# Scores, projections and convolution of a windowed-attention kernel in the four 64x64 quarters of TensorE

**Profile.** One profiled execution on the slowest core, in us unless ns is written; L12 is line 12 of the kernel. 1 busy time (PEld: TensorE's weight loads), 2 busy tenths in 40 slices (PEclk: granted clock), 3 DMA queues, 4 the chain that ended last, 5 costly groups with the idle time before them and its releaser, 6 DMA issues.

```text
span 4643.0 us, 102715 instructions
## 1 busy us (share of the span) xinstructions
PE 3993.1 (86%) x29839; PEld 2663.6 (57%) x29839; DVE 2963.4 (64%) x7301; ACT 2361.2 (51%) x4528; POOL 2687.3 (58%) x3113
## 2 busy tenths in 40 slices
PE   0889999899998999989999899997179999999996
PEld 0657667576675766757657576574045555555553
DVE  2656657466574665746657566574168888888885
ACT  0454545545455454554545545454047666666664
POOL 1345545455454554545545555455547777777777
PEclk9999999999999999999999999998579999999998
DMA  9200101101011110110101101010022222222221
GB/s 284 57 23 17 38 16 41 32 23 38 16 41 30 24 38 16 41 32 22 38 16 41 32 22 38 16 41 16 16 65 76 73 75 74 75 74 76 74 66 29
DMA packets 358574, 215.85 MB, mean 46 GB/s; under 512 B 230355, under 2 KB 332232, under 8 KB 358138
## 3 DMA queue, kind: packets, MB, share of 16 engines
q1 hardware_dynamic: 265498, 125.82, 10.9%
q0 software_dynamic: 63744, 53.26, 4.0%
q10 hardware_dynamic: 28896, 31.20, 2.1%
HBM read 91.70 MB, written 89.99 MB: 39 GB/s over the span
## 4 chain that ended last, share of the span: by engine, by line
PE 37%; issue 18%; DVE 13%; POOL 12%; DMA 10%; ACT 4%; ACTq 2%; DVEq 2%; POOLq 1%; SPq 0%
DMA out_y<-orow,ids 8%; PE banks L1754 4%; POOL rows_scratch L691 4%; POOL k_heads L660 3%; PE banks L1574 3%; POOL v_heads L671 3%; PE banks L1498 3%; DVE weighed L1412 2%; PE banks L1528 2%; PE banks L1560 2%; POOL out_y L747 2%; ACTq L762 2%; PE banks L1538 2%; PE banks L1563 2%; PE banks L1601 2%
## 5 line engine op out<-in xcount | busy, mean ns | idle before, releaser
L691 POOL DMA_INDIRECT rows_scratch<-rows,pos_u x1096 | 1073.2, 979 | 897.6 <-DVEq L1302 481.3
L747 POOL DMA_INDIRECT out_y<-orow,ids x896 | 938.0, 1047 | 327.8 <-issue 243.3
L660 POOL TENSOR_SCALAR k_heads<-k_sb,const 128x392 f32<-128x392 f32 x516 | 310.4, 614 | 634.1 <-ACT k_sb L791 548.7
L952 ACT ACTIVATE g<-banks,bst 128x512 f32<-128x512 f32 x896 | 566.1, 685 | 195.5 <-PE banks L1830 195.3
L1498 PE MATMUL banks<-k_heads,q_diag 128*128 128x196 f32 x2048 | 473.5, 355 | 122.2 <-POOL k_heads L660 81.0
L797 ACT ACTIVATE probs<-probs 128x392 f32<-128x392 f32 x512 | 274.1, 536 | 587.7 <-DVE probs L1059 585.9
L1830 PE MATMUL banks<-xs,wst 128*128 128x512 f32 x1792 | 472.5, 406 | 76.5 <-DVE bst L1376 70.0
L1841 PE MATMUL banks<-g,w2st 128*64 128x512 f32 x1792 | 435.6, 607 | 0.0
L1498 PEld LDWEIGHTS banks<-k_heads,q_diag 128*128 128x128 f32 x2048 | 335.2, 195 | 155.4 <-DVE probs L1059 80.5
L1830 PEld LDWEIGHTS banks<-xs,wst 128*128 128x128 f32 x1792 | 320.2, 188 | 171.7 <-issue 108.2
L1055 DVE TENSOR_REDUCE mx<-banks 128x8 f32<-128x392 f32 x512 | 286.6, 560 | 106.4 <-PE banks L1498 66.6
(11 more groups left out here) (237 smaller groups left out, 7536.0 us busy)
## 6 DMA issues: line engine op xcount, KB each, us to landing
v_all<-v_tok SPq DMA_DIRECT2D x516, 64.0 KB, 2.1
rows_scratch<-pad ACTq DMA_DIRECT2D x14, 2176.0 KB, 20.4
rl<-rows_scratch SPq DMA_DIRECT2D x224, 136.0 KB, 2.1
w2st<-in_W2pair SPq DMA_DIRECT2D x224, 128.0 KB
x_in<-in_x SPq DMA_DIRECT2D x272, 98.0 KB
rows_scratch<-rows,pos_u POOLq DMA_INDIRECT x1096, 2.2
out_y<-orow,ids POOLq DMA_INDIRECT x896
w2st<-in_b2pair SPq DMA_DIRECT2D x224, 0.5 KB
```

The lines of the kernel that those rows point to most:

```text
L660: last = nc.gpsimd.tensor_scalar(k_heads[:, c % 2, :, h, :], k_sb[:, 0], headmask[:, h:h + 1], 1.0, ALU.mult, ALU.mult)
L691: nc.gpsimd.indirect_dma_start(rows_dram, bass.IndirectOffsetOnAxis(ap=pos_u[:, col:col + 1], axis=0), rows[:, col, :], None, bounds_check ...
L747: nc.gpsimd.indirect_dma_start(out_rows, bass.IndirectOffsetOnAxis(ap=ids[:, k % 4, r:r + 1], axis=0), orow[:, k % 4, r, :], None, bounds_ ...
L952: nc.scalar.activation(g[:, k % 2, j, :], bank(j), ACT.Gelu, bias=bst[:, k % 2, j % 2, j // 2:j // 2 + 1]).then_inc(g_done.h, 1)
```

**Starting point.**

- median of 3 runs: 4631.27 us (4630.66 to 4634.67)
- the profiled execution's own time: 4644.79 us
- its span: 4643.0 us
- TensorE busy: 3993.1 us (86%)
- its weight loads: 2663.6 us (57%)
- VectorE busy: 2963.4 us (64%)
- ScalarE busy: 2361.2 us (51%)
- GpSimd busy: 2687.3 us (58%)
- granted TensorE clock, mean: 0.956

**Task.**

```python
qkv = xw.reshape(b, hw, C) @ qkv_w.T + qkv_b          # b = 2048 windows, hw = 49, C = 64
v = ALPHA * v + shortcut
attn = softmax(einsum('bnqd,bnkd->bnqk', q, k) * HD ** -0.5)
x_spa = einsum('bnqk,bnkd->bnqd', attn, v)
x_spa = 0.25 * (x_spa + dwconv3(v) + dwconv5(v) + dwconv7(v))
xo = BETA * x_spa + v
y = silu(xo @ ffn_in_w.T) @ ffn_out_w.T
xo = layernorm(THETA * y + xo) * ln_g + ln_b
t = xo + tanh(layernorm(xo) @ W_ih.T + b_ih + h @ W_hh.T + b_hh)   # h: the step before
t = t + top2_of_8_experts(layernorm(t))               # 64 -> 256 -> gelu -> 64, weighted by a softmax
```

**Modification.** q, k and the scores are computed with one 64x64 quarter of the array for each half. For a pair of windows j = 0 and 1, the even one keeps its half and the odd one goes to the other half, so that four matmuls use four quarters. q loses its zero blocks (q_sb instead of q_diag, evacuated by one instruction instead of two). q, k and v each take banks 0 and 1, one after the other, k one unit later than before; the turned rows use bank 0 and come one unit later. The scores of a unit fill banks 2 and 3, of which there is no second pair. v is projected in eight matmuls with 64 rows instead of four with 128. The upper 32 channels of v are stored in swapped halves for the convolution, by twice as many transfers; it uses four quarters and writes with a stride of 8 elements. On VectorE its additions read and write runs of 8.

```diff
-    q_diag = sa("q_diag", [128, 2, 8, 2, PAD])
+    q_sb = sa("q_sb", [128, 2, 2, 4, PAD])
...
             for j in range(2):
                 for s in range(2):
-                    to, fro = slice(64 * s, 64 * s + 64), slice(64 * j, 64 * j + 64)
-                    sp.dma_start(v_all[to, row:row + 8, :].rearrange("p (q j) k -> p q j k", j=2)[:, :, j, :],
-                                 v_tok[fro, c % 2, :, s, :]).then_inc(v_swapped[c % 2].h, 16)
+                    fro = slice(64 * j, 64 * j + 64)
+                    for side in range(2):
+                        to, ch = slice(64 * (s ^ side), 64 * (s ^ side) + 64), slice(HCH * side, HCH * side + HCH)
+                        sp.dma_start(v_all[to, row:row + 8, ch].rearrange("p (q j) k -> p q j k", j=2)[:, :, j, :],
+                                     v_tok[fro, c % 2, :, s, ch]).then_inc(v_swapped[c % 2].h, 16)
...
-        def evacuate_qk(i, c):
+        def by_parity(wide):
+
+            return PS[:, 0:2, 0:4 * wide].rearrange("p j (q t) -> p j q t", t=wide)
+
+        def evacuate_q(i, c):
             act.wait_ge(q_mm.h, q_mm.upto(i, c + 1))
             act.wait_ge(s_mm.h, s_mm.upto(i, 4 * (c - 1)))
-            src = bank(0)[:, 0:CW].rearrange("p (w t) -> p w t", t=TOK)
-            for s in range(2):
-                p = slice(64 * s, 64 * s + 64)
-                last = nc.scalar.activation(q_diag[p, c % 2, :, s, 0:TOK], src[p], ACT.Identity,
-                                            bias=bq[p], scale=HD ** -0.5)
-            last.then_inc(q_done.h, 1)
+            nc.scalar.activation(q_sb[:, c % 2, :, :, 0:TOK], by_parity(TOK), ACT.Identity, bias=bq, scale=HD ** -0.5
+                                 ).then_inc(q_done.h, 1)
+
+        def evacuate_k(i, c):
             act.wait_ge(k_mm.h, k_mm.upto(i, c + 1))
             act.wait_ge(kh_done.h, kh_done.upto(i, c))
-            nc.scalar.activation(k_sb[:, 0].rearrange("p w t -> p (w t)"), bank(1)[:, 0:CW], ACT.Identity,
-                                 bias=bk).then_inc(k_done.h, 1)
+            nc.scalar.activation(k_sb[:, 0].rearrange("p (j q) t -> p j q t", j=2), by_parity(TOK), ACT.Identity, bias=bk
+                                 ).then_inc(k_done.h, 1)
...
-            dve.wait_ge(v_swapped[c % 2].h, v_swapped[c % 2].upto(i, 4 * (c // 2)))
-            nc.vector.tensor_tensor(v_tok[:, c % 2].rearrange("p q s k -> p (q s) k"),
-                                    bank(0).rearrange("p (n k) -> p n k", k=CH),
-                                    bv[:].unsqueeze(1).broadcast_to([128, 8, CH]), ALU.add).then_inc(v_done.h, 1)
+            dve.wait_ge(v_swapped[c % 2].h, v_swapped[c % 2].upto(i, 8 * (c // 2)))
+            nc.vector.tensor_tensor(v_tok[:, c % 2].rearrange("p q s k -> p s q k"),
+                                    PS[:, 0:2, 0:4 * CH].rearrange("p s (q k) -> p s q k", k=CH),
+                                    bv[:].unsqueeze(1).unsqueeze(1).broadcast_to([128, 2, 4, CH]), ALU.add
+                                    ).then_inc(v_done.h, 1)
 
         def less_max(i, u):
-            sc = bank(2 + u % 2)[:, 0:CW].rearrange("p (g k) -> p g k", k=TOK)
+            sc = PS[:, 2:4, 0:HEADS * TOK].rearrange("p j (h k) -> p j h k", k=TOK)
+            top = mx[:, u % 2, :].rearrange("p (j h) -> p j h", j=2)
             dve.wait_ge(s_mm.h, s_mm.upto(i, u + 1))
-            nc.vector.tensor_reduce(mx[:, u % 2, :], sc, AX.X, ALU.max).then_inc(max_done.h, 1)
+            nc.vector.tensor_reduce(top, sc, AX.X, ALU.max).then_inc(max_done.h, 1)
             dve.wait_ge(max_done.h, max_done.upto(i, u + 1))
 
             dve.wait_ge(pt_mm.h, pt_mm.upto(i, u - 2))
-            nc.vector.tensor_tensor(probs[:, u % 3].rearrange("p h j k -> p (h j) k")[:, :, 0:TOK], sc,
-                                    mx[:, u % 2, :].unsqueeze(2).broadcast_to([128, 8, TOK]), ALU.subtract
+            nc.vector.tensor_tensor(probs[:, u % 3].rearrange("p h j k -> p j h k")[:, :, :, 0:TOK], sc,
+                                    top.unsqueeze(3).broadcast_to([128, 2, HEADS, TOK]), ALU.subtract
                                     ).then_inc(sub_done.h, 1)
...
             for n in range(8):
-                dve.wait_ge(conv_mm.h, conv_mm.upto(i, n + 1))
-                part = xo[:, :, 8 * n:8 * n + 8].rearrange("p n k -> p k n")
-                nc.vector.tensor_tensor(part, bank(n % 2).rearrange("p (k n) -> p k n", n=PAIRS), part, ALU.add
-                                        ).then_inc(conv_done.h, 1)
+                dve.wait_ge(conv_mm.h, conv_mm.upto(i, n // 2 + 1))
+                lo = HCH * (n % 2) + 8 * (n // 2)
+                nc.vector.tensor_tensor(xo[:, :, lo:lo + 8], bank(n % 4).rearrange("p (n k) -> p n k", k=8),
+                                        xo[:, :, lo:lo + 8], ALU.add).then_inc(conv_done.h, 1)
...
-        def project_qk(i, c):
-            x = xT[:, (c // 4) % GROUP, c % 4, :, 0:TOK]
+        def project(i, c, w, done):
+
+            for s in range(2):
+                held = slice(64 * s, 64 * s + 64)
+                x = xT[held, (c // 4) % GROUP, c % 4].rearrange("p (q j) t -> p q j t", j=2)
+                for j in range(2):
+                    to = slice(64 * (s ^ j), 64 * (s ^ j) + 64)
+                    last = mm(bank(j)[to, 0:4 * TOK].rearrange("p (q t) -> p q t", t=TOK), w[held, held],
+                              x[:, :, j, 0:TOK], start=True, stop=True)
+            last.then_inc(done.h, 1)
+
+        def project_q(i, c):
             if c % CHUNKS == 0:
                 pe.wait_ge(xt_done.h, xt_done.upto(i, c + 8))
+            elif c == 1:
+                pe.wait_ge(v_done.h, v_done.upto(i, 1))
             else:
-                pe.wait_ge(v_done.h, v_done.upto(i, c))
-            mm(by_window(bank(0)[:, 0:CW]), wq[:], x, start=True, stop=True).then_inc(q_mm.h, 1)
-            if c > 0:
-                pe.wait_ge(k_done.h, k_done.upto(i, c))
-            if c > 1:
-                pe.wait_ge(trow_done.h, trow_done.upto(i, min(c - 1, CHUNKS)))
-            mm(by_window(bank(1)[:, 0:CW]), wk[:], x, start=True, stop=True).then_inc(k_mm.h, 1)
+                pe.wait_ge(trow_done.h, trow_done.upto(i, c - 1))
+
+            pe.sem_inc(passed.h, 1)
+            project(i, c, wq, q_mm)
+
+        def project_k(i, c):
+            pe.wait_ge(q_done.h, q_done.upto(i, c + 1))
+
+            pe.sem_inc(passed.h, 1)
+            project(i, c, wk, k_mm)
 
         def project_v(i, c):
-
-            pe.wait_ge(q_done.h, q_done.upto(i, c + 1))
+            pe.wait_ge(k_done.h, k_done.upto(i, c + 1))
+            if c == TOT_AT // 4 + 1:
+                pe.wait_ge(totals_done.h, totals_done.upto(i, 1))
+
+            pe.sem_inc(passed.h, 1)
             for q in range(4):
-                last = mm(bank(0)[:, 128 * q:128 * q + 128],
-                          xT[:, (c // 4) % GROUP, c % 4, 2 * q:2 * q + 2, :].rearrange("p a b -> p (a b)"),
-                          wv[:], start=True, stop=True)
+                for s in range(2):
+                    held = slice(64 * s, 64 * s + 64)
+                    last = mm(bank(s)[:, CH * q:CH * q + CH],
+                              xT[held, (c // 4) % GROUP, c % 4, 2 * q:2 * q + 2, :].rearrange("p a b -> p (a b)"),
+                              wv[held, held], start=True, stop=True)
             last.then_inc(v_mm.h, 1)
 
         def scores(i, u):
             if q == 0:
                 pe.wait_ge(q_done.h, q_done.upto(i, c + 1))
                 pe.wait_ge(kh_done.h, kh_done.upto(i, c + 1))
-            if u >= 2:
-                pe.wait_ge(sub_done.h, sub_done.upto(i, u - 1))
+            if u:
+                pe.wait_ge(sub_done.h, sub_done.upto(i, u))
+
+            pe.sem_inc(passed.h, 1)
             for j in range(2):
-                w = 2 * q + j
-                out = bank(2 + u % 2)[:, 0:CW].rearrange("p (h j k) -> p h j k", h=HEADS, j=2)
-                last = mm(out[:, :, j, :], q_diag[:, c % 2, w].rearrange("p a b -> p (a b)"),
-                          k_heads[:, c % 2, w], start=True, stop=True)
+                for s in range(2):
+                    to, held = slice(64 * s, 64 * s + 64), slice(64 * (s ^ j), 64 * (s ^ j) + 64)
+                    last = mm(bank(2 + j)[to, 0:HEADS * TOK], q_sb[held, c % 2, j, q, :],
+                              k_heads[held, c % 2, 4 * j + q].rearrange("p h k -> p (h k)"), start=True, stop=True)
             last.then_inc(s_mm.h, 1)
...
         def turn_rows(i, c, projecting=True):
-            pe.wait_ge(k_done.h, k_done.upto(i, min(c + 2, CHUNKS) if projecting else 1))
-            pe.wait_ge(trow_done.h, trow_done.upto(i, c))
-            if c == TOT_AT // 4 and projecting:
-                pe.wait_ge(totals_done.h, totals_done.upto(i, 1))
+            if projecting and c < CHUNKS - 1:
+                pe.wait_ge(v_done.h, v_done.upto(i, c + 2))
+            else:
+                pe.wait_ge(v_done.h, v_done.upto(i, CHUNKS if projecting else 1))
```

(55 more changed lines are left out.)

**Forecast.** GpSimd was taken to bound the middle of the attention, with TensorE gains only in its first and last chunks and the convolution. Gains of 1 to 3 and 0 to 3 us, less 0.5 to 2, netted 1.6 times 16: 4605 us, range 4535 to 4660.

**Effect.** Slower: a run takes 1.6% more time than it did.

The changed kernel took 4717.8 us, median of ten runs (4656.9 to 4766.9), against 4632.3 us before (4629.1 to 4642.0): a ratio of 1.016, with a 95% interval of 1.013 to 1.019. Three of the ten runs of the changed kernel (4740.5 to 4766.9 us) lie more than 1.5% above its fastest, and the ratio is that of the means without them, 4707.3 against 4633.4 us. The prediction said 4605 us, with a range of 4535 to 4660 us. The profiled execution spans 4702.1 us, with a mean granted clock of 0.902 (0.956 before). The times of the changed kernel spread over 110 us, those before over 13. The spread goes with the granted clock: 4656.9 us at 0.914, 4710 to 4722 us at 0.893 to 0.898, 4766.9 us at 0.883. The profiled execution, at 0.902, is thus milder than most.

What follows compares the result with a forecast made beforehand.

Steps and rivals of the forecast that it cites:

- GpSimd, not TensorE, sets the pace in the middle of the attention: Middle of the attention: GpSimd, busy 9.42 of 12 us, sets the pace; cheaper TensorE wins nothing in about five chunks of eight.
- Quarters save 0.1 to 0.35 us on a unit's scores: Attention's first and last chunks: scores in quarters save 0.1 to 0.35 us of 0.9 a unit; with projections, 1 to 3 an iteration.
- One score buffer and the chained banks cost 0.5 to 2 us an iteration: Attention: lost second score bank, v in twice as many matmuls and chained projections delay first chunk's k heads, 0.5 to 2 us.
- The granted clock stays: Whole kernel: the prediction states no change of clock and gives it no size.
- The convolution gains 0 to 3 us an iteration: Convolution behind the attention, 14.6 us an iteration on the path: weight loads stay in count, so quarters gain 0 to 3 us.
- The strongest way to the other side: Attention: one score buffer makes VectorE wait about 0.3 us in each of 32 units, 4675 us; chance of slower 0.27.
- The sum itself: Whole kernel: savings in attention and convolution less the bank costs give 1.6 us net an iteration, times 16, 26 us.

**Why the prediction was wrong.**

**The outcome and its main cause.** The change made the kernel slower, by a ratio of 1.016 (medians of 4632 and 4718 us), where a gain of 26 us was forecast. The convolution in quarters gained 113 us: with it alone the kernel took 4521 us. The attention lost 197 us, to two causes that are of like size as far as the runs part them: the order that the banks force, and the half clock. The first is not the quarters but what they cost in banks. Each of q, k and v, in quarters, fills two banks, so they and the turned rows were put one behind another through the same banks. This order alone, with every matmul of the attention on the whole array and little more half clock (6.4 us an attention against 3.4), brought 4521 to 4604 us (+83). TensorE stood 108 us before q and k, waiting for ScalarE to empty the bank (other waits got shorter: its idle time rose by 39 us in all), and the k heads of the second chunk came 11.2 us after the first's in place of 9.0. The other 114 us came with the half clock: with q, k and v projected in quarters (and q's evacuation in four instructions, which wasn't parted from them) it was 4660 us (+57) and 18.6 us of half clock an attention, with the scores in quarters and one buffer 4718 us (+57) and 39.6. The sizes hold for this sequence of steps; they don't add up freely, since the quarter scores with their one buffer cost 35 us in the old order.

The Trainium skill, "TensorEngine Tiling (Array Packing)", section "Gotcha 1: PSUM Pressure", says that different row tiles (quarters that read different halves) write to different banks and can't use one bank at the same time; no run here shows that.

**The second cause is the clock, and it turns the gain of quarters into a loss.** In these runs a TensorE with less to do in the chained order was at 1.2 GHz for longer. The attention had 4.8 us of it an iteration before and 39.6 us after, with single stretches of up to 48 us. The end of the attention shows its price: from the k heads of the last chunk to the convolution it took 20.8 us in the mean of nine iterations with next to no half clock there, and 26.1 us in the mean of all fifteen, so an estimate of 5.3 us an iteration, 85 us in sixteen, is half clock in this part alone. With whole-array scores in the same order no end of an attention ran at half clock, and it took 21.9 us. Two pairs of runs show the sign turn. In the old order of the projections, scores in quarters with one buffer were 46 us faster than whole-array scores in one bank (4556 against 4602 us, at the median a clock of 0.946 and 0.947). In the chained order they were 36 us slower than whole-array scores (4718 against 4682 us, clock about 0.895 and 0.925). And three unused matmuls in each unit, 0.55 us by their starts or 280 us in all, cost the changed kernel 6 us only, while half clock fell from 39.6 to 17.4 us an attention. That the clock fell after TensorE had waited is what the stretches show (busy for 0.98 of 3.00 us before one fall, for 1.86 of 3.20 before the next). What releases it isn't settled: it stayed at half from 981 to 1023 us of the trace, where TensorE's records cover 42.00 of 42 us.

The Trainium skill, "TensorE: Matmul & The Clock Gate", section "What's actually happening", says that the throttled state is the default and that activity releases it. The falls behind waits agree; a busy share of 100% at 1.2 GHz for 42 us does not, unless activity means something else than the busy share of the records.

**Step by step:**

- *GpSimd, not TensorE, sets the pace in the middle of the attention, so a cheaper TensorE wins nothing there.* Right. In the same iteration the k heads of chunks 5 to 7 came at 47.3, 58.5 and 70.5 us of its attention, 11.2 and 12.0 us apart, before at 43.4, 55.0 and 67.0, 11.6 and 12.0 us apart.
- *Quarters save 0.1 to 0.35 us on a unit's scores.* Right, at full clock: 0.93 us down to 0.56 for the group of records, or 0.77 to 0.49 from its start to that of the next group. At half clock the same group takes 0.93 us, which is the old time. The timeline of TensorE in the changed kernel:

```profile
1126.73 0.93 PE L1530 MATMUL banks<-k_heads,q_sb 64*64 64x196 f32 x8
...
1132.08 0.66 PE L1542 MATMUL banks<-const,probs 128*128 128x128 f32 x4
...
1133.26 0.56 PE L1530 MATMUL banks<-k_heads,q_sb 64*64 64x196 f32 x8
```

- *One score buffer and the chained banks cost 0.5 to 2 us an iteration.* This is the step that failed. With one bank for whole-array scores alone the kernel lost 81 us, 5.0 us an attention; with the chained order alone 83 us, 3.7 us an attention and 1.2 us behind the convolution. All of the attention's part together cost 12 us an iteration. In the changed kernel the second chunk's k heads came 11.7 us after the first's in place of 9.4 (means), the next two gaps were longer too, and everything behind is late; the last chunk and the drain, where TensorE sets the end, took 26.1 us in place of 20.0.
- *The granted clock stays.* Not said, and assumed. The sum took every duration from rows at a clock of 1.00. The clock of the kernel before already fell for a few microseconds early in every attention (4.8 us at half clock an iteration), and the change made TensorE wait longer just there: in the first 25 us of an attention it was idle for 7.1 us in place of 4.5.
- *The convolution gains 0 to 3 us an iteration, since its count of weight loads stays.* Wrong by more than two: 7.0 us (15.0 to 8.0). The loads of four quarters run side by side as well: the weight loads of its 4096 records fell from 225.8 to 114.8 us of busy time. The mis-sized term was on the right side of the sum and hid how wrong the other was.
- *The strongest way to the other side: VectorE waits 0.3 us in each of 32 units for the one buffer, 4675 us.* The right direction with part of the cause. VectorE's reductions did wait for the scores, 115.6 us in all with one bank for whole-array scores against 69.0 us without, so 0.1 us a unit. The 4675 us don't follow from its own figure either: 0.3 us in 512 units is 154 us, not 44.
- *The sum itself: 1.6 us an iteration, sixteen iterations of about 187 us.* The middles of its three terms give 2.25 us, or 36 us in all, and an iteration before took 193 us. Neither changes the outcome: measured, the terms were +7.0 us for the convolution and -12 for the attention.

**What to carry to other kernels.**

When small matmuls are put side by side into parts of the array, count first the banks that their outputs need, and what then has to wait for a bank to be emptied; here the waits on banks in TensorE's own order cost more than the columns saved. Then ask what TensorE does with the time saved: where another engine sets the pace, less work can mean a lower clock, and then the durations of the old trace hold no more. Put a change of this kind in where TensorE is the limit and runs dense (here the convolution, 113 us), and leave it out where it waits.

**What the runs showed that was not expected.**

- Four quarters run truly side by side, float32 included. By the starts in the trace, the eight records of a unit's scores start at 0, 7, 13, 20 ns and 216, 223, 230, 237 ns (medians at full clock). In the convolution four records start every 110 ns where two did before (109 ns): a round costs the same, whether two or four quarters take part.
- At half clock the convolution hardly suffers: a bank's 32 records took 2.02 us there and 1.97 at full clock (kernel before), while scores in quarters went from 0.56 to 0.93 us.
- Transposes on the whole array that follow a matmul on part of it take 0.656 us for four records, against 0.600 behind one on the whole array (medians at full clock, the changed kernel and the one before). It goes by the group just ahead: in the kernel with quarter scores and the old order it was 0.656 behind the scores and 0.600 behind the whole-array projection of v. So of the 0.27 us that a unit's scores saved, 0.055 went again here. The Trainium skill, "TensorEngine Tiling (Array Packing)", section "Key Properties", says that a change of tiling mode drains the array; this agrees.
- Added TensorE work can be almost free: 280 us of it, by the starts, cost 6 us, while the half clock fell by 22 us an attention.
